# Score pass of a graph transformer block: squares, weighted values and weighted one-hots made by ScalarE in small operations

**Profiler page.** The page is one execution under the profiler, slowest core; times in us unless marked ns, Lnnn a source line. Parts: engine busy times, 40 slices in busy tenths (PEclk is TensorE's granted clock), DMA queues, the critical chain, the costliest instruction groups (busy, mean ns, idle before and its releaser), DMA issues. The chain is left out here.

```text
span 2280.0 us, 42495 instructions
## 1 busy us (share of the span) xinstructions
PE 1926.5 (84%) x11761; PEld 1353.0 (59%) x11761; DVE 1598.9 (70%) x6778; ACT 478.8 (21%) x1531; POOL 1289.8 (57%) x1300
## 2 busy tenths in 40 slices
PE   8997887888888788888786888888889489999997
PEld 5554555555455455555454555565656389888886
DVE  6776988898988898988897676666677423333333
ACT  6671111111111111111110011111111133333332
POOL 0007777777777777777774676765676222222222
PEclk9998988898989898989997897877687589999998
DMA  7967888888878878878885897876787745555552
GB/s 235 235 210 217 243 242 234 241 243 236 246 234 240 245 231 237 244 235 244 241 236 168 233 288 227 254 225 221 229 266 232 259 161 182 186 193 181 185 169 65
DMA packets 287957, 507.02 MB, mean 222 GB/s; under 512 B 59024, under 2 KB 199730, under 8 KB 287580
## 3 DMA queue, kind: packets, MB, share of 16 engines
q1 hardware_dynamic: 212556, 279.91, 39.3%
q0 software_dynamic: 75152, 224.23, 33.9%
HBM read 394.78 MB, written 112.83 MB: 223 GB/s over the span
## 5 line engine op out<-in xcount | busy, mean ns | idle before, releaser
L836 POOL DMA_INDIRECT pool_mem<-node_tab,main x592 | 608.8, 1028 | 350.4 <-issue 345.3
L1655 POOL DMA_INDIRECT main<-node_tab,main x294 | 285.6, 971 | 149.7 <-issue 78.1
L960 PE MATMUL psum<-main 32*128 32x258 f32 x1568 | 234.6, 466 | 118.7 <-DVE main L1081 117.1
L970 PE MATMUL psum<-pool_mem,ident 128*128 128x258 f32 x592 | 205.7, 478 | 36.0 <-DMA pool_mem<-node_tab,main 35.7
L2655 POOL DMA_INDIRECT out_dram<-pool_mem x56 | 56.6, 1011 | 307.9 <-DVE pool_mem L2750 307.9
L836 POOL DMA_INDIRECT main<-node_tab,main x192 | 192.0, 1000 | 58.5 <-issue 57.6
L2740 DVE TENSOR_TENSOR pool_mem<-psum,xn_all 128x256 f32<-128x256 f32 x56 | 23.8, 425 | 282.7 <-PE psum L2695 282.7
L960 PEld LDWEIGHTS psum<-main 32*128 32x128 f32 x1568 | 105.3, 201 | 190.8 <-DVE main L1081 156.2
L2695 PE MATMUL psum<-main,pool_mem 128*128 x896 | 207.1, 385 | 8.4 <-issue 8.2
L1857 PEld LDWEIGHTS psum<-tab_sum,pool_mem 128*128 128x128 f32 x1004 | 146.1, 227 | 113.0 <-DVE pool_mem L2011 85.8
L2685 PEld LDWEIGHTS psum<-pool_mem,xn_all 128*128 128x128 f32 x1792 | 210.9, 194 | 2.8
(11 more groups left out here) (281 smaller groups left out, 3448.9 us busy)
## 6 DMA issues: line engine op xcount, KB each, us to landing
main<-kept_rows SPq DMA_DIRECT2D x98, 640.0 KB, 5.5
xn_all<-in_L_ffn_w_dram SPq DMA_DIRECT2D x56, 1024.0 KB, 5.0
kept_rows<-pool_mem SPq DMA_DIRECT2D x74, 640.0 KB, 5.3
kept_rows<-main SPq DMA_DIRECT2D x24, 640.0 KB, 5.5
node_tab<-pool_mem SPq DMA_DIRECT2D x49, 258.0 KB, 3.5
main<-proj_t SPq DMA_DIRECT2D x392, 32.2 KB
pool_mem<-node_tab,main POOLq DMA_INDIRECT x592
moe_in<-zeros SPq DMA_DIRECT2D x32, 258.0 KB, 5.0
```

Of the source, the lines that this page charges most:

```text
L836: g.indirect_dma_start(source_rows(r, u, ZW + D), None, node_tab, bass.IndirectOffsetOnAxis(ap=edges[:, 0, HALF * k + u:HALF * k + u + 1], ...
L960: mm = pe.matmul(psum[:, Z_BANK[q], 0:ZW], hot_T[h][rows_q, j * P:(j + 1) * P], t_win[rows_q, h, :], start=True, stop=(pair in BY_VECTOR), ...
L970: pe.matmul(psum[:, Z_BANK[u % GROUPS_W], 0:ZW], ident[:, :], source_rows(r, u, ZW), start=False, stop=True).then_inc(s_z, 1)
L1655: g.indirect_dma_start(rows_g[k % R3][:, u - KEEP, 0:n], None, node_tab, bass.IndirectOffsetOnAxis(ap=edges[:, 0, HALF * k + u:HALF * k + ...
```

**Starting point.**

| what | us |
|---|---|
| median of three runs | 2276.48 |
| lowest and highest of them | 2275.68, 2289.41 |
| the profiled execution's own time | 2281.87 |
| its span, first to last instruction | 2280.0 |
| score pass, first to last gather issued (L836) | 172.9 to 1211.4 |

**Reference program.**

```python
# graph attention
z = proj_s[src] + proj_t[dst]
z = jnp.where(z >= 0, z, NEG_SLOPE * z)
e = (z @ W_attn.T)[:, 0]
m = jax.ops.segment_max(e, src, num_segments=n)
e_exp = jnp.exp(e - m[src])
denom = jax.ops.segment_sum(e_exp, src, num_segments=n)
alpha = e_exp / denom[src]
agg = jax.ops.segment_sum(feature[src] * alpha[:, None], dst, num_segments=n)
...
# linear attention, 8 heads of 64
k = instance_norm(k)
v = instance_norm(v)
dots = jnp.einsum('bhnd,bhne->bhde', k, v)
```

**Change tried.** ScalarE takes over three things from VectorE, in the score pass alone. The weighted one-hots: `values` (one VectorE product of 128 x 512) becomes eight ScalarE copies of 128 x 64, each with a column of the exponentials as its scale, at the end of `step(k)`, ahead of `mix(k + 2)`. The sums of squares: the one square of 128 x 512 becomes eight of 128 x 64, each of which also gives its sum over the 64 values (accum_out) straight into head_sq, and both head_sums of a tile are gone from VectorE. The semaphores count accordingly: s_vexp goes up by 8 in a half and s_sq by 16 in a tile. ScalarE now waits for hi_hots of its half (s_hot) before it goes on; VectorE's first norm step waits for all 16 squares of its tile.

```diff
                         act.activation(scale_w[h], neg_max[:, 1 - h:2 - h], ACT.Exp, scale=-1.0, bias=neg_max[:, h:h + 1]).then_inc(s_ex2, 1)
+                        wait(act, s_hot, 3 * k + 2)
+                        wait(act, s_tab, k - 1)
+                        wait(act, s_exp, k + 1)
+                        for u in range(HALF):
+                            act.activation(vals[h][:, u, :], hi_w[h][:, u, :], ACT.Copy, scale=expo_w[h][:, u:u + 1]).then_inc(s_vexp, 1)
...
                         wait(act, s_kv, 2 * i + j + 1)
-                        act.activation(squares_w[:, j, :], psum[:, 4 + j, :], ACT.Square).then_inc(s_sq, 1)
+                        for q in range(HEADS):
+                            act.activation(squares_w[:, j, q * DH:(q + 1) * DH], psum[:, 4 + j, q * DH:(q + 1) * DH], ACT.Square,
+                                           accum_out=head_sq[:, j, q:q + 1]).then_inc(s_sq, 1)
...
                         wait(pe, s_hot, 3 * k + 3)
-                        wait(pe, s_vexp, k + 1)
+                        wait(pe, s_vexp, HALF * k + HALF)
...
-                    def values(k):
-                        h = k % 2
-                        wait(v, s_hot, 3 * k + 2)
-                        wait(v, s_tab, k - 1)
-                        wait(v, s_exp, k + 1)
-                        v.tensor_tensor(vals[h], hi_w[h], expo_w[h].unsqueeze(2).to_broadcast([P, HALF, HIS]), ALU.mult).then_inc(s_vexp, 1)
-
-                    def head_sums(i, j):
-                        wait(v, s_sq, 2 * i + j + 1)
-                        wait(v, s_red, i)
-                        dve.done(v.tensor_reduce(head_sq[:, j, :], squares_w[:, j, :].rearrange("p (h d) -> p h d", d=DH), AX.X, ALU.add))
...
                         if n == 0:
-                            head_sums(i, 1)
-                            dve.wait()
+                            wait(v, s_sq, 2 * HEADS * (i + 1))
                             v.tensor_scalar(head_var, head_sq, 1.0 / DH, LN_EPS, ALU.mult, ALU.add).then_inc(s_red, 1)
...
-                    head_sums(0, 0)
...
-                        values(k)
                         lo_hots(k, 1)
...
                             mix_values(k // 2)
-                        elif k // 2 + 1 < PASSES:
-                            head_sums(k // 2 + 1, 0)
```

More of the change, by code:

```diff
@@ L874, in step @@
                         wait(act, s_nm, k + 1)
-                        wait(act, s_vexp, k - 1)
+                        wait(act, s_vexp, HALF * (k - 1))
                         act.activation(expo_w[h], score_all[:, HALF * k:HALF * (k + 1)], ACT.Exp, bias=neg_max[:, h:h + 1]).then_inc(s_exp, 1)
                         act.activation(scale_w[h], neg_max[:, 1 - h:2 - h], ACT.Exp, scale=-1.0, bias=neg_max[:, h:h + 1]).then_inc(s_ex2, 1)
+                        wait(act, s_hot, 3 * k + 2)
[3 more added lines that the diff above has]
+                            act.activation(vals[h][:, u, :], hi_w[h][:, u, :], ACT.Copy, scale=expo_w[h][:, u:u + 1]).then_inc(s_vexp, 1)
                     def bring(i):
@@ L1124, in hi_hots @@
                         hi = attr[:, 1, HALF * k:HALF * (k + 1)].unsqueeze(2).to_broadcast([P, HALF, HIS])
-                        wait(v, s_vexp, k - 1)
+                        wait(v, s_vexp, HALF * (k - 1))
                         v.tensor_tensor(hi_w[k % 2], hi, count[:, 0:HIS].unsqueeze(1).to_broadcast([P, HALF, HIS]), ALU.is_equal).then_inc(s_hot, 1)
-                    def values(k):
-                        h = k % 2
-                        wait(v, s_hot, 3 * k + 2)
-                        wait(v, s_tab, k - 1)
-                        wait(v, s_exp, k + 1)
-                        v.tensor_tensor(vals[h], hi_w[h], expo_w[h].unsqueeze(2).to_broadcast([P, HALF, HIS]), ALU.mult).then_inc(s_vexp, 1)
-                    def head_sums(i, j):
-                        wait(v, s_sq, 2 * i + j + 1)
-                        wait(v, s_red, i)
-                        dve.done(v.tensor_reduce(head_sq[:, j, :], squares_w[:, j, :].rearrange("p (h d) -> p h d", d=DH), AX.X, ALU.add))
                     def merge(k):
```

**Estimate beforehand.** GpSimd's back-to-back gathers were taken to bound the score pass; -6 (values), 0 (head sums), 0 (ScalarE's chain) and -1 (pass end) made -7 us, 2275 from the profiled execution, 2269.5 from the median; range 2246 to 2300.

**Outcome.** Run time went down by 1.3%.

Median of the changed kernel 2238.64 us (2234.76 to 2247.36, 4 runs), of the kernel before 2276.08 us (4 runs); ratio on record 0.9865, 95% interval 0.9829 to 0.99. The medians lie 37 us apart, 1.6%; the ratio puts it at 1.35%, 31 us, with 23 to 39 us in its interval. Forecast were 7 us, and 2238.64 lies under the range's lower end of 2246. A second set of runs of the same kernel gave 2237.86 us and a ratio of 0.9884 (0.9821 to 0.9946), that is 26 us. (The weighted values of the linear attention, `mix_values`, stay on VectorE in the changed kernel, though the title names them.)

A forecast was written before the change was run, and what follows sets the result against it.

The forecast's parts named there:

- What bounds the pass: Score pass: GpSimd issues 784 gathers back to back, 1.25 us each at the least, 10.0 us a half; other engines follow.
- stretch: Score pass gathers: their time over 0.946 us each, some 58 us, all that a change of VectorE's work can win.
- The reading by which 101 us less of VectorE work would count in full: Rival, score pass: VectorE is the bound, removed work counts in full, at most -58 us, giving 2218; chance 0.04.
- The price of the small ScalarE operations: ScalarE, each half: eight weighted copies at 0.25 and eight squares at 0.24 us, together 3.9, bounds 3.4 and 6.2.
- Their chain lies under the pace: Score pass: new waits on ScalarE's copies and squares stay under GpSimd's pace, 19.3 against about 21.0 us a pair; cost 0.
- TensorE's new wait: TensorE's keys_or_values in odd-to-even halves waits for ScalarE's bring, about 1 us in 48 places.
- the margin of 1.7: Score pass, two halves: the room left under GpSimd's pace for the new waits, 1.7 us.
- The slower rival: Score pass: ScalarE's chain becomes the bound through keys_or_values waiting for bring; 2305 to 2340 us; chance 0.15.
- The end of the pass: After the last gather: two L1133 and a head sum less, last weighted copies later; -1 us.
- Head sums: VectorE, score pass: removing 98 x 0.68 us of reductions that stretch no gather, hidden by GpSimd's pace; 0 us.
- values off VectorE: Score pass: removing L1133 ends its 6.3 us of stretch, catches elsewhere may shift; -6 us, bounds -58 and +9.
- gathers fall into gaps: Rival, score pass: VectorE's operations lock to GpSimd's starts, half the remaining 52 us of stretch goes; 2243 us; chance 0.11.

The follow-up runs named there:

- the fillers: Two kernels: changed kernel plus 0.68 us VectorE reductions with one SBUF input, where the values stood or where both head_sums stood; ratios to before 0.9824 and 0.9827.
- the run with 24 copies: Changed kernel with 24 idle 128x64 ScalarE copies ahead of the key copy in every odd half; 2388.44 us, ratio to before 1.0555.

**Why the prediction was wrong.**

What bounds the pass: right, and shown. Gathers back to back in both profiles, and pass less stretch the same to 6 us in eleven executions. The reading by which 101 us less of VectorE work would count in full stands refuted by the fillers, each of which gave back half of VectorE's relief for 5 and 9 us in the trace and nothing that the medians show.

The price of the small ScalarE operations: right. 0.25 for a weighted copy as taken, 0.20 against 0.24 for a square with its read. Of the two quarters of a microsecond that stand beside it from the Trainium skill (ScalarE: Activation LUTs, "What ACT_TABLE_LOAD costs"), the one for the copies follows from its formula and agrees with the trace; the formula has no term for reading an accumulator, so it doesn't give the one for the squares.

Their chain lies under the pace; TensorE's new wait was 0.4 us and not 1, and 1.3 us more on it cost nothing, as the margin of 1.7 said. The slower rival is real from a longer chain on, and it was priced too low: I gave the lower clock 0.9 us a pair, and in the run with 24 copies it cost 1.9 in L1003 alone (3.78 against 1.88 at the median; 1.5 in the half shown).

The end of the pass: right. From the last gather's start to the end of the pass it is 24.9 us before and 23.2 after, 1.7 less, where 1 was taken.

Head sums: "no stretch: 0 us" was wrong by 7 to 9 us. They caught no gather, but what stands behind them moved.

The step that failed is *values off VectorE*, "I take -6". The mechanism, that gathers are stretched by VectorE operations with two SBUF inputs, was right, and so was L1133's own share, 6.3. Mis-sized was what I left nearly unchanged, the stretch behind the remaining operations: it went from 52 to 27 us. So the stretch fell by 31 us where 6 were taken; by the single changes 22 to 23 of it came with the values and 7 to 9 with the head sums. I had taken it by chance, 0.12 us for each 0.69 us of port time, and had seen that today's catches agreed with that (42 against 34 for the one-hots). They agreed by accident. Both kernels repeat their stretch to about 2 us, and one line moved shifts it by 21. It isn't a lottery to average over: VectorE's operations have preferred places between the gathers' starts, the same in both executions of a kernel. Of the 48 lo_hots part 0 in even halves, 25 and 32 in the two executions of before start between 0.2 and 0.3 of the way from a gather's start to the next; of the changed kernel's, 19 and 22 in the first tenth. They aren't at one place in every half either. "Places matter by some 10 us either way" should have been 30.

The rival "gathers fall into gaps" names what happened: 2243 given, 2238.64 measured, at a chance of 0.11. Its reason, that VectorE's waiting locks it into harmless places, isn't borne out: with half of the waiting time filled the stretch stayed at 32 and 36, and with all the waiting time left but lo_hots moved it was 49. That the changed kernel's order is a good one is luck of the placement, as far as these runs show. Why just this order is good and the other not, I can't derive; nothing here tells how to compute the places ahead of time.

Open: the rest of the span was 4 to 17 us shorter in the changed kernel's executions than in those of before. The stages there hold the same instructions, and other kernels' remainders spread from 1187.5 to 1206.9 us; I take it for scatter and haven't shown it.

**What to carry to other kernels.**

Where GpSimd issues gathers back to back, its time is their count times a fixed price plus what VectorE's operations with two SBUF inputs add; look at the mean against the median of the gathers' line first. That addition depends on the place of each such operation against the gathers' starts, here by up to 21 us for one operation moved, and came out the same to about 2 us when a kernel ran again: try the few legal orders and measure them, before any operation is moved to another engine. Work moved to an idle engine as small operations cost nothing here so long as its chain stayed under the pace. Past that, 3.6 us of copies made the odd half 6.0 us longer; 1.9 of the rest is four matmuls that TensorE, back from its wait, ran at the lower clock.

**What the runs showed of the hardware that I had not expected.**

One operation's place decides 21 us: the same program with lo_hots part 1 behind weigh_row and hot has 48.9 us of stretch, and 27.2 in its usual place.
A tensor_scalar from 64 bytes to 64 floats takes 272 ns, and eight of them keep VectorE busy for 1.5 us (136.0/92) where one 128 x 512 operation takes 0.69. With 128 bytes it is 298 ns each and 1.8 us for eight, where lo_hots took two of 0.69.
